# Fused attention and expert layers on one core: where expert weights land, which banks the first layer uses, and the order of the work around the expert loop

### What is the reference?

```python
# attention, 12 heads of 32
q, k, v = xn @ Wq.T, xn @ Wk.T, xn @ Wv.T + bv        # xn = layernorm(x)
a = einsum('bnhd,bmhd->bhnm', q, k) * SCALE + adj
x = x + (softmax(a) @ v).reshape(B, N, D) @ Wo.T + bo
# experts: 4 of them, 2 for each graph, chosen for the whole graph
u = layernorm(x)
logits = u.mean(axis=1) @ router_w.T + router_b
top_v, top_i = top_k(logits, 2); gates = softmax(top_v)
h = act[e](u @ w1[e] + b1[e])         # act: gelu, silu, mish, gelu; width 768
y = sum over the two of gate * (h @ w2[e] + b2[e]) + u
out = x + layernorm(y) * ln_g + ln_b
```

### Which lines change?

- The second-layer weights, high and low, become one buffer of 18,432 columns for each partition, laid over attention's tiles in the order in which these die. Eight loads fill it, each by stretches of columns (`under`) instead of one expert's high or low half; the first is issued in step B - 3, the last after the last output projection. The DRAM copy has the partition outermost. The loads of b1 and b2 change places and queues.
- The first layer of a graph's second job writes banks 7 and 6, that of its first job banks 0 and 1. It waits for the bias addition of two jobs before, not of the job before.
- ScalarE's first activation is issued inside step B + 2 and waits for fewer stores than it did after the last step.
- The low halves and the rounding of the attended values of the last two graphs move from GpSimd and ScalarE to VectorE.
- VectorE's order in a job changes (the low halves ahead of the layer-norm sums, the output bias last, the gate copy after the hidden halves); the second half of the routing is one graph later.
- The end of the last layer norm: VectorE subtracts the mean and multiplies by ln_g, and later scales and adds x in one operation; GpSimd adds ln_b to x ahead of it. Three GpSimd operations behind the scaling are gone.
- The last job uses other tiles and banks for its transposes, and is transposed ahead of the second layer of the job before it.
- The loop covers graphs 4 to 59 in two turns of 28 graphs.

```diff
-        w2_lo = sb("w2_lo", [P, E, FC, D], F32R)
-        w2_hi = sb("w2_hi", [P, E, FC, D], F32R)
         hid = [sb(f"hid{k}", [P, 2, HALF]) for k in range(K)]
-        half_t = sb("half_t", [P, 2, HALF])
+        w2_both = sb("w2_both", [P, 2, E, FC, D], F32R)
...
+        under = {}
+        edge = 0
+        for name, tiles in (("unused", (unused,)), ("qk0", (q_t[0], k_t[0])), ("xt1", (xt_hi[1], xt_lo[1])), ("adj", adj_in), ("qk1", (q_t[1], k_t[1])), ("att0", (att[0],)),
+                            ("prob0", (prob[0],)), ("att1", (att[1],)), ("fold", (fold,)), ("prob1", (prob[1],)),
+                            ("pt", pt), ("inv_t", (inv_t,)), ("inv_sum", inv_sum), ("ot0", (ot[0], ot_hi[0], ot_lo[0])),
+                            ("ot1", (ot[1], ot_hi[1], ot_lo[1]))):
+            width = sum(math.prod(tile[:].shape[1:]) for tile in tiles)
+            under[name] = (edge, edge + width)
+            edge += width
+        assert edge == 2 * E * FC * D
...
             engine.wait_ge(routed, 2)
-            with engine.Fori(1, B // 4 - 1) as i:
-                for m in range(4):
-                    step(i * 4 + m, m, i)
+            with engine.Fori(0, 2) as i:
+                for j in range(B // 2 - 4):
+                    step(i * (B // 2 - 4) + 4 + j, j % 4, i * (B // 8 - 1) + 1 + j // 4)
...
-        hid_ps, at_ps, y_ps = bank[0:2], bank[2:4], bank[4:6]
+
+        hid_ps, at_ps, y_ps = (bank[0:2], (bank[7], bank[6])), bank[2:4], bank[4:6]
+
+        def last_job(b, k):
+            return isinstance(b, int) and (b, k) == (B - 1, K - 1)
+
+        def act_tiles(b, k):
+
+            if last_job(b, k):
+                return tuple(ut_in[i][:].rearrange("p s c n -> p (s c) n") for i in range(2)) + (hid_ps[0],)
+            return at_hi, at_lo, at_ps
 
...
             load_xz(0, 0)
+            sp.dma_start(b2_wide[:].rearrange("p e d -> p (e d)"), b2.rearrange("(o e) d -> o (e d)", o=1).partition_broadcast(P)).then_inc(b2_loaded, 16)
             load_xz(1, 1)
...
             def load_rest():
-                sp.wait_ge(routed, 2)
+
+                sp.wait_ge(logit_mm, 2)
                 load_xz(2, 2)
-                load_xz(3, 3)
...
+                if isinstance(b, int) and b == 2:
+
+                    sp.wait_ge(routed, 2)
+                    load_xz(3, 3)
...
                 reached(pe, ut_loaded[m % 2], 16 * (2 * lap + m // 2 + 1))
                 for s in range(2):
-                    reached(pe, hid_done, 2 * i + s - 1)
-                    last = split_product(hid_ps[s][:, 0:HALF], [(ut_in[m % 2][:, 0, c, :], ut_in[m % 2][:, 1, c, :]) for c in range(DC)],
+                    reached(pe, hid_done, 2 * i + s - 3)
+                    if isinstance(i, int) and i == 1:
+
+                        pe.wait_ge((v_done, x1_done)[s], B)
+                    if isinstance(i, int) and i == 3 and s == 0:
+                        pe.wait_ge(logits_taken, 2)
+                    last = split_product(hid_ps[k][s][:, 0:HALF], [(ut_in[m % 2][:, 0, c, :], ut_in[m % 2][:, 1, c, :]) for c in range(DC)],
                                          [tuple(w[:].rearrange("p e c f -> p (e c f)")[:, bass.ds(e * (DC * F) + (c * F + s * HALF), HALF)]
                                                 for w in (w1_hi, w1_lo)) for c in range(DC)])
...
-            pe.wait_ge(pooled_done, B)
-            pe.wait_ge(pt_vec, B)
-            pe.wait_ge(ot_done, B)
-            pe.wait_ge(inv_taken, B)
-
             def transpose_act(b, k):
                 i = b * K + k
-                reached(pe, at_lo_done, 2 * i)
+                _, _, banks = act_tiles(b, k)
+                if last_job(b, k):
+                    pe.wait_ge(hid_done, 2 * i)
+                else:
+                    reached(pe, at_lo_done, 2 * i)
                 for c in range(FC):
                     if c % DC == 0:
                         reached(pe, a_ready[k], 2 * b + c // DC + 1)
-                    last = nc.tensor.transpose(at_ps[c // DC][:, (c % DC) * P:(c % DC + 1) * P],
+                        if isinstance(i, int) and i == 0:
+                            pe.wait_ge((pt_vec, pooled_done)[c // DC], B)
+                    last = nc.tensor.transpose(banks[c // DC][:, (c % DC) * P:(c % DC + 1) * P],
                                                hid[k][:, c // DC, (c % DC) * P:(c % DC + 1) * P], ident[:])
                 last.then_inc(at_mm, 1)
 
             def second_layer(b, k, m, e):
                 i = b * K + k
+                hi, lo, _ = act_tiles(b, k)
                 if k == 0:
                     reached(pe, z_added, b - 1)
+                    if isinstance(b, int) and b < 2:
+                        pe.wait_ge((ot_done, inv_taken)[b], B)
                 for s in range(2):
                     reached(pe, at_lo_done, 2 * i + s + 1)
                     chunks = range(s * DC, (s + 1) * DC)
-                    last = split_product(y_ps[m % 2][:, 0:D], [(at_hi[:, c, :], at_lo[:, c, :]) for c in chunks],
-                                         [tuple(w[:].rearrange("p e c d -> p (e c d)")[:, bass.ds(e * (FC * D) + c * D, D)]
-                                                for w in (w2_hi, w2_lo)) for c in chunks],
+                    last = split_product(y_ps[m % 2][:, 0:D], [(hi[:, c, :], lo[:, c, :]) for c in chunks],
+                                         [tuple(w.rearrange("p e c d -> p (e c d)")[:, bass.ds(e * (FC * D) + c * D, D)]
+                                                for w in (w2_both[:, 1], w2_both[:, 0])) for c in chunks],
                                          start=k == 0 and s == 0, stop=k == K - 1 and s == 1)
                 last.then_inc(y_mm, 1)
 
...
                     first_e = choice(b, k) if graph(b, 0) and not ahead else None
                     if graph(b, -1):
                         second_e = choice(b - 1, k)
-                        transpose_act(b - 1, k)
+                        if not last_job(b - 1, k):
+                            transpose_act(b - 1, k)
+                        if last_job(b - 1, k + 1):
+                            transpose_act(b - 1, k + 1)
...
-                            pe.wait_ge(w2_loaded, 32 * E)
+                            pe.wait_ge(w2_loaded, 16 * 8)
...
-            def load_w2(half, e):
-                act.dma_start((w2_lo, w2_hi)[half][:, e].bitcast(F32), w2_dram[half, e]).then_inc(w2_loaded, 16)
+            def load_w2(first, last):
+
+                cols = slice(under[first][0], under[last][1])
+                act.dma_start(w2_both[:].rearrange("p h e c d -> p (h e c d)")[:, cols].bitcast(F32),
+                              w2_dram.rearrange("p h e c d -> p (h e c d)")[:, cols]).then_inc(w2_loaded, 16)
...
                     load_w1_hi(0)
                 if h == B - 4:
                     act.wait_ge(xn_done, B)
-                    act.dma_start(b2_wide[:].rearrange("p e d -> p (e d)"), b2.rearrange("(o e) d -> o (e d)", o=1).partition_broadcast(P)).then_inc(wide_loaded, 16)
+                    act.wait_ge(v_mm, B - 2)
                     act.wait_ge(qk_mm, 2 * B - 2)
+                    act.dma_start(b1_wide[:].rearrange("p e s f -> p (e s f)"), b1.rearrange("(o e) f -> o (e f)", o=1).partition_broadcast(P)).then_inc(b1_loaded, 16)
                     load_w1_hi(1)
                 if h == B - 3:
                     act.wait_ge(qk_mm, 2 * B)
                     load_w1_hi(2)
+                    act.wait_ge(s_mm, B - 2)
+                    load_w2("unused", "qk0")
 
             def load_under_values():
                 act.wait_ge(v_mm, B)
                 load_w1_hi(3)
-                act.dma_start(b1_wide[:].rearrange("p e s f -> p (e s f)"), b1.rearrange("(o e) f -> o (e f)", o=1).partition_broadcast(P)).then_inc(wide_loaded, 16)
+                load_w2("xt1", "xt1")
 
             def load_under_scores():
                 act.wait_ge(s_mm, B)
-                load_w2(0, 0)
                 act.wait_ge(exp_done, HEADS * (B - 1))
                 act.wait_ge(fold_done, FOLDS * (B - 1))
-                load_w2(0, 1)
+                act.wait_ge(pt_mm, PTC * (B - 1))
+                load_w2("qk1", "prob0")
 
             def load_under_exps():
                 act.wait_ge(exp_done, HEADS * B)
                 act.wait_ge(fold_done, FOLDS * B)
-                load_w2(0, 2)
+                load_w2("att1", "fold")
+                act.wait_ge(max_done, QUAD * B)
+                load_w2("adj", "adj")
 
             def load_under_probs():
                 act.wait_ge(pt_mm, PTC * B)
-                load_w2(0, 3)
+                load_w2("prob1", "prob1")
 
             def load_under_attended():
                 act.wait_ge(ot_done, B)
-                load_w2(1, 0)
-                load_w2(1, 1)
+                act.wait_ge(wo_mm, B - 1)
+                load_w2("pt", "ot0")
 
             def load_under_output():
                 act.wait_ge(wo_mm, B)
-                load_w2(1, 2)
-                load_w2(1, 3)
```

(205 more changed lines are left out.)

97 lines of the change are left out of this document (25 added, 72 removed).

### Where does the old version spend its time?

How to read it: one execution, slowest core, us unless ns; L and a number is a source line. 1 busy time by engine, 2 the same in 40 slices (tenths; PEclk the granted TensorE clock), 3 DMA queues, 4 the chain that set the end, 5 groups by cost and what they waited for, 6 DMA issues and landing times.

```text
span 1657.8 us, 45212 instructions
## 1 busy us (share of the span) xinstructions
PE 1598.8 (96%) x12756; PEld 1533.7 (93%) x12757; DVE 1179.8 (71%) x3677; ACT 957.1 (58%) x2821; POOL 827.4 (50%) x1235
## 2 busy tenths in 40 slices
PE   8999999999999999859999999999999999999997
PEld 7999999999999999759999999999999999999997
DVE  5888888888888878737755665676677667566764
ACT  6899999999999988832422222333334323243431
POOL 4888888888888877612232333232323223322333
PEclk9999999999999999979999999999999999999999
DMA  6444443355555533872222222222221222222220
GB/s 194 144 141 140 133 141 128 136 173 171 179 178 172 175 127 124 293 292 63 63 73 72 71 72 72 72 72 72 72 72 57 64 71 70 72 72 72 72 69 33
DMA packets 93743, 188.19 MB, mean 114 GB/s; under 512 B 10336, under 2 KB 57440, under 8 KB 91872
## 3 DMA queue, kind: packets, MB, share of 16 engines
q1 hardware_dynamic: 91520, 169.39, 31.3%
q10 hardware_dynamic: 2016, 16.52, 2.7%
HBM read 108.80 MB, written 77.07 MB: 112 GB/s over the span
## 4 chain that ended last, share of the span: by engine, by line
PE 87%; DVE 5%; issue 3%; ACT 3%; POOL 1%; DMA 1%; DVEq 1%; ACTq 0%; POOLq 0%; SPq 0%
PE bank L423 67%; PE bank L497 5%; PE bank L622 4%; PE bank L450 3%; PE bank L520 3%; PE bank L537 2%; PE bank L529 1%; PE bank L506 1%; DVE half_t L1289 1%; DVE inverse L1296 1%; DVE inverse L1292 1%; ACT inverse L889 1%; ACT at_hi L856 1%; DMA ut_scratch<-ut_out 1%; DVE hid L1184 1%
## 5 line engine op out<-in xcount | busy, mean ns | idle before, releaser
L423 PE MATMUL bank<-w_hi,ut_in 128*128 x1536 | 423.8, 343 | 10.1 <-DVE hid L1184 8.9
L685 ACT ACTIVATE prob<-att,neg_max 128x128 f32<-128x128 f32 x768 | 297.3, 390 | 14.8 <-DVE neg_max L1044 11.2
L423 PEld LDWEIGHTS bank<-w_hi,ut_in 128*128 128x128 f32 x1536 | 281.5, 189 | 15.2 <-issue 15.0
L880 ACT ACTIVATE hid<-hid 128x384 f32<-128x384 f32 x192 | 95.1, 526 | 318.0 <-DVE hid L1184 305.2
L423 PE MATMUL bank<-w_hi,at_hi 128*128 x768 | 258.3, 336 | 5.0 <-DVE at_lo L1261 5.0
L1012 POOL TENSOR_SCALAR rs_z<-mv_z 128x1 f32<-128x1 f32 x64 | 14.7, 230 | 497.0 <-DVE mv_z L1315 450.0
L1261 DVE SCALAR_TENSOR_TENSOR at_lo<-bank,gate_col,at_hi 128x384 fp32r<-128x384 f32 x256 | 146.1, 612 | 162.9 <-ACT at_hi L856 162.9
L423 PE MATMUL bank<-w_lo,ut_in 128*128 x768 | 258.2, 336 | 0.0
L423 PE MATMUL bank<-w_hi,at_lo 128*128 x768 | 257.0, 335 | 0.0
L423 PE MATMUL bank<-w_lo,at_hi 128*128 x768 | 256.6, 334 | 0.0
L856 ACT ACTIVATE at_hi<-bank,gate_col 128x384 fp32r<-128x384 f32 x256 | 134.6, 577 | 170.0 <-PE bank L622 168.2
(11 more groups left out here) (135 smaller groups left out, 3826.5 us busy)
## 6 DMA issues: line engine op xcount, KB each, us to landing
xu_scratch<-xu SPq DMA_DIRECT2D x64, 384.0 KB, 2.3
ut_scratch<-ut_out SPq DMA_DIRECT2D x64, 384.0 KB, 2.7
ut_in<-ut_scratch SPq DMA_DIRECT2D x64, 384.0 KB, 3.0
xz<-xu_scratch SPq DMA_DIRECT2D x64, 384.0 KB, 3.1
x_in<-in_x SPq DMA_DIRECT2D x32, 384.0 KB, 4.9
xu<-in_x SPq DMA_DIRECT2D x32, 384.0 KB, 4.2
out_dram<-xz SPq DMA_DIRECT2D x64, 192.0 KB, 1.9
w_lo<-in_L_ffn_w SPq DMA_DIRECT2D x4, 1152.0 KB, 6.0
```

The costliest lines, as they stand in the source:

```text
L423: last = nc.tensor.matmul(acc, lhs[c][a], rhs[c][b], start=start and n == 0, stop=stop and n == len(terms) - 1)
L685: nc.scalar.activation(prob[g][:, hh, :], att[g][:, head, :], ACT.Exp, bias=neg_max[g][:, head:head + 1], scale=-1.0, accum_out=row_sum[g] ...
L880: nc.scalar.activation(hid[k][:, s], hid[k][:, s], ACT.Gelu).then_inc(a_ready[k], 1)
```

### How long did it take before?

| what | value |
|---|---|
| time, median of 3 runs | 1659.62 us |
| the profiled execution's own time | 1659.58 us |
| its span in the profile | 1657.8 us |
| TensorE matmul busy | 1598.8 us (96%) |
| VectorE busy | 1179.8 us (71%) |
| ScalarE busy | 957.1 us (58%) |
| GpSimd busy | 827.4 us (50%) |
| the chain that ended last, share of TensorE | 87% |

### Did it help?

New time over old: 1.0115, so slower.

The changed kernel takes 1679.08 us (median of 4 runs, 1677.91 to 1679.82) against 1659.75 us for the kernel before: the ratio is 1.0115, with an interval of 1.0097 to 1.0132. It is slower by 19 us, where 24 us less was forecast. The profiled execution took 1678.41 us, its span is 1676.6 us.

The account below looks back on a forecast made before the run. The prediction took TensorE, busy for 96% of the span, to bound the kernel, so only its gaps could be won: 14 + 6 + 4 = 24 us, giving 1635.5 us, with a range of 1624 to 1647 us.

Parts of the forecast that it names:

- the strongest way to a slower kernel: Gate copy behind VectorE's hidden halves delays ScalarE: 0.62 us in each of 128 jobs, 79 us added; slower: chance 0.04.
- The passage: From attention to experts: TensorE's waits for the first activation and GpSimd's low halves shrink, 14 us gained.
- The banks for each job: In the loop: VectorE may empty the first-layer banks one job later, 6 us of TensorE's 7.4 us waits gained.
- The end: Last job: no wait for halves after its transposes, and three GpSimd operations leave the chain, 4 us gained.
- The longer loop: Loop body of the expert phase: brings nothing visible, as no wait shows at its turns.

### Why the forecast had the wrong sign

The forecast was 1635.5 us, by gains of 14 us at the passage from attention to the experts, 6 us in the loop and 4 us at the end. The last two were sized well, the first 2 to 4 us too low. What failed is the term that it left out of its sum, and so put at nothing: VectorE's new order within a job, by which the layer-norm sums stand behind the low halves of the activations. The changed kernel took 1679.08 us; with these sums alone put back ahead of the low halves it took 1632.61 us. So the main cause of the slowdown is where the sums stand, and it costs 46.5 us, nearly twice all gains together. The reverse holds as well: the kernel before with only this part of the change took 1708.55 us, against 1660.2 us.

- The cause. In each job VectorE has one stretch with nothing to do: the low halves need ScalarE's high halves, and these need TensorE's transposes, which start only behind a second layer. Before the change the sums of the graph two before (an addition, the statistics, their aggregation) ran in that stretch and were free. The change put them, and a new subtraction, behind the low halves. There they are followed by the Mish steps or by an operation that waits for GpSimd's answer, and then by the hidden halves of the next job, from which all of that job's activation hangs. In one such job 4.6 us passed between the low halves and the hidden halves, of which 0.87 us was idling for GpSimd; VectorE had idled 2.61 us ahead of the low halves. In the jobs around Mish, where VectorE has no slack, TensorE then waited 18.1 us for Mish's last operation and 17.1 us for the low halves, in 29 pieces from 830 to 1580 us, against 10.5 us in all before. Away from Mish a job takes 6.90 us in both kernels. The Trainium skill has the ground for this on its page "PSUM — Partial Sum Buffer", section "Engine vs sequencer instructions": the queues of ScalarE, VectorE and GpSimd are strictly first in, first out. The traces agree: in that same job TensorE had finished the first layer by 1024.0 us, and the hidden halves started at 1027.27 us, behind the operation that waited for GpSimd and the output bias.
- How the loss shows in TensorE's time. In the profiled executions the changed kernel's span is 43.3 us longer than with the sums put back. TensorE idles for 71.8 us against 39.7 us, which is 32.1 us of it, and is busy for 1604.8 us against 1593.6 us with the same 12,756 instructions, which is the other 11.2 us; the mean granted clock is 0.992 against 0.995.
- How the 46.5 us divide. With only the layer norm's last operation, the one that waits for GpSimd, moved one job later the kernel took 1661.13 us, about 18 us less than the changed kernel. That takes away the wait and the operation's own time, and in the new place it is shorter (0.62 us for 1.21 us). The other 28.5 us stay while the sums stand behind the low halves; what the moved operation costs in its new place is in them and wasn't measured alone. The place of the output bias, last in the job, costs nothing: 1632.94 us with it moved back too.
- The forecast did name VectorE's order as the strongest way to a slower kernel, but by the copy of the gates, which now follows the hidden halves, and gave a slower kernel a chance of 0.04. That copy is still behind the hidden halves in the kernel of 1632.61 us, so it isn't the cause. The forecast looked at what each operation waits for, and not at what stands behind it and where the idle time of its engine lies.
- The passage: 14 us were forecast, as 9 of the 13.9 us that TensorE waited for the first activation and 5 of the 7.8 us for GpSimd's low halves, with a part lost to a wait for weights. The first wait went whole and 4.0 us of the second, and no wait for the weights of the second layer came, though the DMA engines were still 0.84 busy from 720 to 740 us. TensorE is busy for 51.2 us of the 60 us from 690 on, against 35.7 us before, which is 15.5 us; its granted clock there is 0.94 against 0.80 too. By 760 us, where the 7,600th of its 12,756 instructions starts at 757.1 us in the changed kernel and at 775.5 us in the kernel before, the gain is 18 us; with the sums put back alone, or with the bias too, it is 16 and 17 us.
- The banks for each job: 6 us were forecast. With one pair of banks again, but the sums ahead, the kernel took 1638.4 us, against 1632.61 us, so they are worth 5.8 us. In the changed kernel the wait for these banks is gone too, but what that is worth there wasn't measured.
- The end: 4 us were forecast. The wait of 1.41 us ahead of the last job's second layer is gone, and from VectorE's addition behind the last matmul to the end of the span it takes 5.8 us instead of 8.4 us, so about 4 us.
- The longer loop: the forecast said that it brings nothing. The changed kernel with the loop of four graphs took 1677.94 us, which can't be told from it. With the sums put back no run tried the old loop, but the trace shows a cost at the one turn: a wait of 2.45 us and about 1.8 us at a lower clock, some 4 us.
- The range: 1647 us was said to be a passage that gives back only a third and 1624 us one that gives back nearly everything. A third of the 21.7 us of waits, with the other 10 us, gives 1642 us, and all of them 1628 us, so the range was wider than its reasons.

The gains at the passage, by the banks and at the end, 16 to 18, 6 and 4 us, are 26 to 28 us, and the kernel with the sums put back beats the one before by 27.6 us. The turn of the longer loop should take some 4 us off that sum, so 4 to 6 us stay open; single executions of that kernel spread by 4.4 us.

### What carries over to other kernels?

On an engine that works through its queue in order, look for the one place in a job where it idles for a producer, and put the work that nobody is in a hurry for ahead of that wait, never between it and what the next job hangs from. An operation that waits for another engine's answer belongs behind something that takes as long as the answer. And when a change bundles several gains with a new order, price the order by the busiest kind of job (Mish here, on a VectorE that is busy for only 73% of the span): a mean busy share hides it.

### What did the runs show of the hardware?

- Some waits cost more than their length. Around the longest wait for Mish in the changed kernel, 3.67 us from 1175.67 us on, the granted clock is 0.73 from 1175 to 1181 us and 0.80 from 1181 to 1190 us, so TensorE ran at the lower of its two levels, 1.2 GHz instead of 2.4 GHz, for a part of each:
```profile
1175.00:1181.00 6.00, 2.33 (x12) 2.02 (x11) 5.48 (x9) 1.69 (x3) 1.65 (x2) 0.73 0.21 55
1181.00:1190.00 9.00, 9.00 (x46) 8.97 (x46) 2.86 (x6) 2.55 (x6) 0.00 (x0) 0.80 0.14 45
```
  The six transposes took 1.54 us instead of the 0.66 us of other jobs, and the 36 matmuls behind them 7.99 us instead of 6.25 us: 2.6 us on top of the 3.67 us. TensorE is busy for 11.2 us longer than with the sums put back, for the same instructions; other waits of this kind are the likely reason, as the mean granted clock is 0.992 against 0.995.
- VectorE's last operation of the layer norm (L1389, two inputs in SBUF) has a mean of 1.21 us in the loop of the changed kernel and 0.71 us with the sums put back. In the slow form it starts at 1025.55 us, while GpSimd adds ln_b to x from 1025.39 to 1026.40 us; alone it takes 0.62 us. The Trainium skill's page "SBUF — State Buffer", section "Who interferes with whom", says that a VectorE instruction with two SBUF inputs contends with a GpSimd instruction that reads SBUF, and that the port pair they share is an exclusive lock. The trace agrees in the main: it ends at 1026.81 us, 0.41 us behind GpSimd's, which is most of the 0.62 us that it takes alone. The low halves, with one input in SBUF and one in PSUM, take 1.14 us for two both with and without GpSimd's addition beside them.
- A turn of the long loop can be seen where nothing hides it: with the sums put back TensorE waited 2.45 us at its one turn, and the clock, granted at 0.88 from 1162 to 1167 us and 0.86 from 1167 to 1175 us, then cost about 1.8 us more (transposes of 1.14 us instead of 0.66 us, a group of 7.55 us instead of 6.25 us). The Trainium skill's page "Runtime: NRT & Kernel Launch", section "Instruction fetch mechanics", says that a taken branch to a target outside the fetched window stalls until it is fetched; the wait is marked as issue, with no semaphore behind it, which fits but doesn't prove it.
